# A Perceiver block on one core: butterfly weights by quarters, the first batch's k through its own scratch in two queues, 112-row loads of the later k, and a new order of SyncE's queue

**Trace summary.** The page is one execution under the profiler, slowest core; times in us unless marked ns, Lnnn a source line. Parts: engine busy times, 40 slices in busy tenths (PEclk is TensorE's granted clock), DMA queues, the critical chain, the costliest instruction groups (busy, mean ns, idle before and its releaser), DMA issues.

```text
span 274.5 us, 9295 instructions
## 1 busy us (share of the span) xinstructions
PE 235.6 (86%) x3741; PEld 154.4 (56%) x3741; DVE 207.0 (75%) x400; ACT 187.2 (68%) x391; POOL 160.6 (58%) x235
## 2 busy tenths in 40 slices
PE   6818879999965999799998999999699999998773
PEld 4615156456732765576665665666466666655462
DVE  4654736898871697588889899998699998975430
ACT  2232012898952698397987898889679889999641
POOL 5349520579782589574895595984949688500100
PEclk9977555999995799799999999999989999999998
DMA  6797984479899869997999912599942981000001
GB/s 185 201 286 220 202 231 143 136 211 293 258 186 257 204 157 248 322 265 237 201 205 255 332 42 91 129 209 225 223 133 99 378 326 49 4 2 2 2 0 45
DMA packets 30756, 49.38 MB, mean 180 GB/s; under 512 B 5335, under 2 KB 21959, under 8 KB 30199
## 3 DMA queue, kind: packets, MB, share of 16 engines
q1 hardware_dynamic: 25655, 37.57, 50.7%
q0 software_dynamic: 2624, 9.44, 11.2%
q10 hardware_dynamic: 2432, 1.74, 2.2%
HBM read 33.80 MB, written 14.94 MB: 178 GB/s over the span
## 4 chain that ended last, share of the span: by engine, by line
PE 38%; DMA 16%; DVE 11%; SPq 11%; ACT 9%; issue 8%; POOL 5%; POOLq 0%; ACTq 0%; DVEq 0%
PE ps_o L1242 12%; DVE smax L857 7%; SPq L337 7%; ACT probs L728 7%; PE ps_a L1204 6%; PE ps_c L1189 6%; DMA stage_w<-in_w_down 4%; PE ps_a L1134 4%; DMA kstack<-k_scratch 4%; PE ps_a L1126 3%; DMA ctxT<-in_ctxT 3%; DMA k_scratch<-kparts 2%; DMA cols<-in_bias_cols 1%; DMA q_scratch<-qparts 1%; SPq L353 1%
## 5 line engine op out<-in xcount | busy, mean ns | idle before, releaser
L857 DVE TENSOR_REDUCE smax<-ps_c 128x1 f32<-128x512 f32 x256 | 160.0, 683 | 35.8 <-PE ps_c L1189 35.2
L728 ACT ACTIVATE probs<-ps_a 128x512 f32<-128x512 f32 x256 | 138.9, 599 | 25.4 <-PE ps_a L1204 22.8
L1189 PE MATMUL ps_c<-kstack,qstack 64*128 64x512 bf16 (+1 forms) x256 | 85.0, 405 | 9.7 <-DMA kstack<-k_scratch 5.8
L1242 PE MATMUL ps_o<-probs,vt 128*9 128x128 f32 x2048 | 82.6, 279 | 2.6 <-ACT probs L728 1.5
L1204 PE MATMUL ps_a<-qstack,kstack 64*128 64x128 bf16 (+1 forms) x928 | 75.6, 221 | 0.8 <-DVE krest L844 0.8
L1242 PEld LDWEIGHTS ps_o<-probs,vt 128*9 128x9 f32 x2048 | 44.0, 91 | 25.7 <-ACT probs L728 8.3
L1204 PEld LDWEIGHTS ps_a<-qstack,kstack 56*128 56x128 bf16 (+1 forms) x928 | 51.4, 95 | 1.5 <-DVE krest L844 1.4
L1189 PEld LDWEIGHTS ps_c<-kstack,qstack 64*128 64x128 bf16 (+1 forms) x256 | 23.7, 95 | 46.0 <-issue 26.7
L510 POOL TENSOR_TENSOR kparts<-krest,kparts 128x512 bf16<-128x512 f32 x16 | 18.5, 1158 | 9.1 <-DVE kparts L849 8.2
L503 POOL CAST kparts<-krest 128x512 bf16<-128x512 f32 x12 | 7.4, 616 | 28.2 <-DVE krest L844 28.2
L1134 PE MATMUL ps_a<-wv_sb,ctxT 128*128 128x128 f32 x112 | 19.1, 326 | 3.8 <-issue 2.3
(11 more groups left out here) (138 smaller groups left out, 255.4 us busy)
## 6 DMA issues: line engine op xcount, KB each, us to landing
kstack<-k_scratch SPq DMA_DIRECT2D x15, 832.0 KB
k_scratch<-kparts SPq DMA_DIRECT2D x84, 128.0 KB, 4.2
stage_w<-in_w_up POOLq DMA_DIRECT2D x9, 512.0 KB, 8.2
stage_w<-in_w_down POOLq DMA_DIRECT2D x9, 512.0 KB, 7.4
ctxT<-in_ctxT SPq DMA_DIRECT2D x16, 256.0 KB, 9.0
kstack<-in_mask SPq DMA_DIRECT2D x4, 1024.0 KB, 10.6
k_scratch<-kparts ACTq DMA_DIRECT2D x12, 128.0 KB, 3.6
k_scratch<-kstack SPq DMA_DIRECT2D x4, 256.0 KB
```

The source lines that it names most:

```text
L728: nc.scalar.activation(probs[:, n % PROBS, e, h, :], ring(("key", n, e, h)), ACT.Exp).then_inc(p_ready[h], 1)
L857: nc.vector.tensor_reduce(smax[:, g % 2, e, h, c:c + 1], ps_c[:, n % 3, :], AX.X, ALU.max).then_inc(a_max, 1)
L1189: nc.tensor.matmul(ps_c[:, n % 3, :], qstack[at, p, S * b:S * b + S], kstack[at, b % 2, p, 512 * c:512 * c + 512], start=True, stop=True). ...
L1242: ins = nc.tensor.matmul(ps_o[32 * j:32 * j + DK + 1, 0:S], vt[:, b % VT, 4 * c + t, 4 * z + j, :], probs[:, n % PROBS, e, h, 128 * t:128 ...
```

**Timings so far.**

| | us |
|---|---|
| time, median of 3 runs (lowest to highest) | 279.86 (277.97 to 280.01) |
| the profiled execution: its own time | 276.31 |
| the profiled execution: span in the trace | 274.5 |
| busy: PE / PEld / DVE / ACT / POOL | 235.6 / 154.4 / 207.0 / 187.2 / 160.6 |
| mean granted clock of TensorE (share of full speed) | 0.916 |
| share of the DMA engines: q1 (SyncE) / q0 (GpSimd) / q10 (ScalarE) | 50.7% / 11.2% / 2.2% |

**Computes.**

```python
def butterfly(y, weights, dim):          # stage n pairs index i with i ^ 2**n
    for stage in range(weights.shape[0]):
        s = 2 ** stage
        yr = y.reshape(*lead, dim // (2 * s), 2, s)
        a, b = yr[..., 0, :], yr[..., 1, :]
        w = weights[stage].reshape(dim // (2 * s), s, 2, 2)
        y = stack([w[..., 0, 0] * a + w[..., 0, 1] * b,
                   w[..., 1, 0] * a + w[..., 1, 1] * b], axis=-2).reshape(*lead, dim)
    return y

x = x + cross_attention(layernorm(x), ctx, ctx, mask)   # q (4,128,128), ctx (4,2048,128)
x = x + self_attention(layernorm(x))                    # 128 x 128 per batch
h = layernorm(x) @ W_exp + b_exp                        # 128 -> 512
h = gelu(butterfly(h, up_weights, 512) + up_bias)
h = butterfly(h, down_weights, 512)
x = x + h @ W_con + b_con + down_bias
```

**Modification.** Three things are changed. The first batch's k goes to a scratch of its own (`k_first`, 32 rows, two puts a chunk in place of six) and is loaded from there by SyncE and ScalarE, two loads for each head and piece; its projection weights and bias are permuted for that, and the rows of ones are written by a memset of `kstack` alone. Later batches keep their six puts a chunk; their rows of ones shrink from 8 for each pair to 4 for each head, so that a pair's rows stand next to each other in memory, and each pair is one load of 112 contiguous rows (the last one 104). The butterfly weights of the seven lower stages are the same for four quarters of the hidden size taken apart, so `up_y` and `down_y` are kept with 32 rows of each quarter on 128 partitions for them, and four loads (two of seven stages, two of two) replace 18; between the lower and the upper stages y goes through a DRAM scratch to change its layout. SyncE's order, the quotas and the places of three projections are new.

```diff
-SLOTS, FOOT = 48, 8
+SLOTS, FOOT = 48, 4
+FIRST_LOADS = ((0, 32, 0), (32, 16, 8))
+PAIR_ROWS = 128 - SLOT_ROW[0]
...
-        QUOTA = (0, 2, 1, 2, 1, 2, 1, 2, 1, 2, 1, 2, 1, 2, 0, 0)
+        QUOTA = ((0, 0, 0), (0, 0, 1), (0, 0, 1), (0, 0, 2), (0, 0, 2), (0, 0, 1), (0, 0, 1), (0, 0, 1), (0, 0, 1), (0, 0, 2), (0, 0, 1), (0, 0, 2), (0, 0, 2), (0, 0, 2), (0, 0, 1), (0, 0, 0))
...
+        def put_k_first(eng, c, slot):
+            eng.wait_ge(*((k3_ready, c + 1) if slot == 0 else (k1_ready, c + 1)))
+            sl = slice(512 * c, 512 * c + 512)
+            src = kparts[:, 0:2, sl] if slot == 0 else kparts[:, 2:3, sl].broadcast_to([128, 2, 512])
+            eng.dma_start(k_first[8 * slot:8 * slot + 16, :, sl].rearrange("(i d) h k -> (d h) i k", i=2), src).then_inc(k_out[c], 16)
+
+        def get_k_first(eng, z, c0, c1, done, heads=(0, 1)):
+            eng.wait_ge(ones_ready, z + 1)
+            for c in range(c0, c1):
+                eng.wait_ge(k_out[c], 32)
+            for row, n, r in FIRST_LOADS:
+                for h in heads:
+                    src = k_first[r:r + n, :, 512 * c0:512 * c1].rearrange("r (z e h) k -> r z e h k", z=QUADS, e=2)
+                    at = SLOT_ROW[h] + row
+                    eng.dma_start(kstack[at:at + n, 0, 2 * z:2 * z + 2, 512 * c0:512 * c1], src[:, z, :, h, :]).then_inc(done, 16)
...
-        def get_k(eng, b, z, c0, c1, done):
-            eng.wait_ge(ones_out, 16 * (b + 1 if b < 2 else B))
-            for c in range(c0, c1):
-                eng.wait_ge(k_out[c], 96 * (b + 1))
-            src = k_scratch[b].rearrange("(p e) r k -> (e r) p k", e=2)[0:MEM_ROWS + SLOTS, 2 * z:2 * z + 2, 512 * c0:512 * c1]
-            eng.dma_start(kstack[SLOT_ROW[0]:SLOT_ROW[1] + SLOTS, b % 2, 2 * z:2 * z + 2, 512 * c0:512 * c1], src).then_inc(done, 16)
+        def get_k(eng, b, z, done):
+            if z == 0:
+                eng.wait_ge(ones_out, 16 * (b if b < 2 else B - 1))
+                for c in range(CHUNKS):
+                    eng.wait_ge(k_out[c], 32 + 96 * b)
+            mem = k_scratch[b].rearrange("h r k -> (h r) k")
+            for p in (2 * z, 2 * z + 1):
+                rows = PAIR_ROWS if p < PAIRS - 1 else 2 * MEM_ROWS
+                eng.dma_start(kstack[SLOT_ROW[0]:SLOT_ROW[0] + rows, b % 2, p, :],
+                              mem[2 * MEM_ROWS * p:2 * MEM_ROWS * p + rows, :]).then_inc(done, 16)
...
@@ SyncE's list @@
-            put_ones(sp, 0)
-            put_k(sp, 0, 0, 1)
             put_q(sp, 0, 0, 3)
-            put_k(sp, 0, 0, 2)
+            put_k_first(sp, 0, 0)
             put_q(sp, 0, 4, 2)
             put_q(sp, 0, 3, 1)
-            put_k(sp, 0, 1, 1)
-            get_k(sp, 0, 0, 0, 1, k_in_first[0])
-            put_k(sp, 0, 1, 2)
+            get_k_first(sp, 0, 0, 1, k_in_first[0], (0,))
+            put_k_first(sp, 1, 0)
             get_q(sp, 0, (0,), 0, 2, q_in_first)
-            put_k(sp, 0, 2, 1)
-            put_k(sp, 0, 2, 2)
-            put_k(sp, 0, 3, 1)
-            get_k(sp, 0, 0, 1, 2, k_in_first[1])
-            put_k(sp, 0, 3, 2)
             for c in range(2, CHUNKS):
-                get_k(sp, 0, 0, c, c + 1, k_in_first[c])
+                put_k_first(sp, c, 0)
+            for c in range(1, CHUNKS):
+                get_k_first(sp, 0, c, c + 1, k_in_first[c], (0,))
             get_q(sp, 0, (0,), 2, PAIRS, q_in[0])
-            get_k(sp, 0, 1, 0, CHUNKS, k_in[0][1])
-            for c in range(CHUNKS):
+            for c in range(2):
                 load_ctx(1, c)
-            get_k(sp, 0, 2, 0, CHUNKS, k_in[0][2])
+            get_k_first(sp, 1, 0, CHUNKS, k_in[0][1], (0,))
+            for c in range(2, CHUNKS):
+                load_ctx(1, c)
...
 @@ ScalarE's list @@
-            put_k(act_e, 0, 0, 0)
+            put_k_first(act_e, 0, 2)
             for c in range(1, CHUNKS):
                 take(("prep", 0, "k", c), K_BANK[c])
-                put_k(act_e, 0, c, 0)
+                put_k_first(act_e, c, 2)
...
+            get_k_first(act_e, 0, 0, 1, k_in_first[0], (1,))
             get_q(act_e, 0, (1,), 0, 2, q_in_first)
             for c in range(1, CHUNKS):
                 take(("prep", 0, "v", c), V_BANK[c])
+            for c in range(1, CHUNKS):
+                get_k_first(act_e, 0, c, c + 1, k_in_first[c], (1,))
             get_q(act_e, 0, (1,), 2, PAIRS, q_in[0])
+            get_k_first(act_e, 1, 0, CHUNKS, k_in[0][1], (1,))
             take_xn(1)
+            get_k_first(act_e, 2, 0, CHUNKS, k_in[0][2], (1,))
+            get_k_first(act_e, 3, 0, CHUNKS, k_in[0][3], (1,))
...
-            def load_stage(n):
-                src = w_up[n] if n < STAGES else w_down[2 * STAGES - 1 - n]
-                gp.dma_start(stage_w[:, n % 2, :], src.partition_broadcast(128)).then_inc(in_stage[n % 2], 16)
+            def load_low(turn):
+                size = LOW * HID // 2
+                gp.dma_start(stage_w[:].rearrange("p a w -> p (a w)")[:, 0:size],
+                             w_low[turn].rearrange("q s w -> q (s w)").unsqueeze(1).broadcast_to([HB, 32, size])).then_inc(in_low, 16)
+            def load_high(turn):
+                gp.dma_start(stage_w[:].rearrange("p s w -> p (s w)"), w_high[turn].rearrange("s w -> (s w)").partition_broadcast(128)).then_inc(in_high, 16)
...
+            def save_y(n):
+                up = n == LOW
+                y = (up_y if up else down_y)[:, n % 2, :]
+                gp.wait_ge(stage_done, n)
+                if up:
+                    gp.dma_start(y_scratch[0].rearrange("q (r e) l -> (q r) (e l)", e=HB), y).then_inc(y_saved, 16)
+                    load_high(0)
...
+            def take_y(n):
+                up = n == LOW
+                y = (up_y if up else down_y)[:, n % 2, :]
+                gp.wait_ge(y_saved, 16 if up else 32)
...
 @@ TensorE, among the six waves ahead @@
+                    elif (m, e) == (2, 1):
+                        put(("prep", 1, "v", 0), V1_BANK[0])
                     elif (m, e) == (3, 0):
-                        put(("prep", 1, "v", 0), V1_BANK[0])
-                    elif (m, e) == (3, 1):
                         pe.wait_ge(v_ready, 2)
                         put(("prep", 1, "v", 1), V1_BANK[1])
```

More of the change, by code:

```diff
@@ L40, in perceiver_block @@
     HB = HID // 128
-    STAGES = w_up.shape[0]
+    LOW, HIGH = w_low.shape[2], w_high.shape[1]
+    STAGES = LOW + HIGH
     VT = 3
@@ L68, in perceiver_block @@
         identb = sb("identb", [128, 128], BF16)
-        cols = sb("cols", [128, 5])
+        cols = sb("cols", [128, 6])
         abq_s = sb("abq_s", [128, 1])
@@ L73, in perceiver_block @@
         out_bias = sb("out_bias", [128, D])
-        wq_sb, wk_sb, wv_sb, wo_sb = (sb(n, [128, D]) for n in ("wq_sb", "wk_sb", "wv_sb", "wo_sb"))
+        wq_sb, wk_sb, wkh_sb, wv_sb, wo_sb = (sb(n, [128, D]) for n in ("wq_sb", "wk_sb", "wkh_sb", "wv_sb", "wo_sb"))
         aq_sb, ak_sb, av_sb = (sb(n, [128, D]) for n in ("aq_sb", "ak_sb", "av_sb"))
@@ L295, in k_loaded, with k_bias @@
         def k_loaded(b, z):
-            return k_in[b % 2][z], 16 * (b // 2 + ((b % 2, z) != (0, 0)))
+            return k_in[b % 2][z], 32 * (b // 2 + b % 2) + (64 if b % 2 == 0 and z > 0 else 0)
+        def k_bias(b):
+            return cols[:, 1:2] if b == 0 else cols[:, 5:6]
         def ring(task):
@@ L311, in perceiver_block @@
         PIECES = [("blocks", 0)] + [("stage", n) for n in range(STAGES)] + [("row", 0)] + [("stage", n) for n in range(STAGES, 2 * STAGES)]
-        QUOTA = (0, 2, 1, 2, 1, 2, 1, 2, 1, 2, 1, 2, 1, 2, 0, 0)
+        QUOTA = ((0, 0, 0), (0, 0, 1), (0, 0, 1), (0, 0, 2), (0, 0, 2), (0, 0, 1), (0, 0, 1), (0, 0, 1), (0, 0, 1), (0, 0, 2), (0, 0, 1), (0, 0, 2), (0, 0, 2), (0, 0, 2), (0, 0, 1), (0, 0, 0))
         pieces_of, at_piece = [], 0
[L314 to L317, removed]
+        for quotas in QUOTA:
+            pieces_of.append([])
+            for quota in quotas:
+                pieces_of[-1].append(PIECES[at_piece:at_piece + quota])
+                at_piece += quota
+        assert at_piece == len(PIECES)
         def masked(eng):
@@ L373, in load_ctx, with put_chunk @@
                 sp.dma_start(ctxT[:, b % 2, sl], ctxT_in[b % B, :, sl]).then_inc(in_ctx[b % 2][c], 16)
+            def put_chunk(b, c):
+                for part in range(3):
+                    put_k(sp, b, c, part)
             sp.dma_start(x_sb[:, 0, :], x[0]).then_inc(in_x, 16)
@@ L381, in _ @@
             sp.dma_start(wv_sb[:], w_v).then_inc(in_wv, 16)
-            put_ones(sp, 0)
-            put_k(sp, 0, 0, 1)
             put_q(sp, 0, 0, 3)
-            put_k(sp, 0, 0, 2)
+            put_k_first(sp, 0, 0)
             put_q(sp, 0, 4, 2)
             put_q(sp, 0, 3, 1)
-            put_k(sp, 0, 1, 1)
-            get_k(sp, 0, 0, 0, 1, k_in_first[0])
-            put_k(sp, 0, 1, 2)
+            get_k_first(sp, 0, 0, 1, k_in_first[0], (0,))
+            put_k_first(sp, 1, 0)
             get_q(sp, 0, (0,), 0, 2, q_in_first)
```

(206 more changed lines are left out.)

39 lines of the change are left out of this document (19 added, 20 removed).

**Outcome.** Change in run time: +7.2%.

| | before | after |
|---|---|---|
| time, median of 10 runs (lowest to highest), us | 278.17 (272.68 to 281.79) | 294.61 (291.17 to 297.6) |
| ratio after to before, 95% interval | | 1.072 (1.063 to 1.081) |
| span of the profiled execution, us | 274.5 | 294.2 |
| busy PE / DVE / ACT / POOL, us | 235.6 / 207.0 / 187.2 / 160.6 | 235.0 / 208.3 / 187.9 / 147.2 |
| moved by GpSimd's DMA queue, MB | 9.44 | 4.99 |

The changed kernel is slower by 7%. (The ratio leaves disturbed runs out, so it is not quite the quotient of the medians.) The engines do the same work as before, and the bytes fell as planned; the time went into waiting.

What follows compares the result with a forecast made beforehand. VectorE was taken to set the pace, busy 207.0 of 274.5 us, so its idle time could be won: 4 us early, 6 between 70 and 120 us, 3 near 178, together 13; 279.9 - 13 = 267 us, range 260 to 276.

Steps and rivals of the forecast that it cites:

- Weight traffic of 9.4 MB falls to about 4, so the DMA is calmer: Butterfly weight loads: traffic cut from 9.4 MB to about 4 MB, plus 1 MB for moving y, leaving a calmer DMA.
- The 6 us of VectorE's idle time counted from the calmer DMA between 70 and 120 us: VectorE, 70 to 120 us: fewer weight bytes and earlier puts win back 6 of 16.3 us idle.
- The missing wait for weights near 178 us gives 3 us: GpSimd near 178 us: no more wait for a 512 KB weight broadcast of 11.89 us, worth 3 us.
- Context issued some 3 us earlier gives 4 us: Second batch's context load, 27 to 40 us: issued some 3 us earlier, 4 of 5.2 us idle back.
- the idle time of that stretch that the prediction meant to get back: VectorE, 27 to 40 us: busy 7.83 of 13 us, with 4 of the 5.2 us idle to come back.
- The way to slower that I named: First batch's chunks all stored before loads, GpSimd waiting in order for y: 4 us net later, 284 us; slower 0.07.
- its other 9 us: The 6 us of idle time between 70 and 120 us and the 3 us from the wait near 178 us.

**Why the prediction was wrong.**

The prediction was 267 us; the kernel took 294.61.

**The main cause.** The changed kernel loads the weights of the seven lower butterfly stages in one DMA of 896 KB whose source has four quarters outermost, each broadcast to 32 partitions. That DMA ran on about four of the 16 DMA engines: in the stall from 75 to 85 us, with the kernel otherwise nearly at rest, the mean share of the engines was 0.23 to 0.26, at 76 to 77 GB/s, and the load took a median of 21.0 us where a load of 1 MB broadcast straight to 128 partitions took 9.3. The Trainium skill says as much in "DMA: Bandwidth & Descriptors", section "Rules for kernel authors": an outermost dim of fewer than 16 confines a whole DMA to at most that many engines; the trace agrees, with 0.23 to 0.26 beside 4/16. With one quarter broadcast to all 128 partitions, as many bytes in the same place (the other three quarters' weights left out), the load took 5.8 us and the kernel 268.16 us; the first load's packets took as long as before, but sixteen and not four of them were under way for most of the time. With four loads of one quarter each, it was 4.7 us each and 271.99 us. Both kernels are faster than the kernel before (ratios 0.967 and 0.977, with intervals that end at 0.984 and 0.991), so this one access pattern accounts for the whole loss, and it hid a gain.

**How 896 KB cost some 20 us.** In two ways. The first load went out as SyncE put the last of the second batch's k. That put, 128 KB, took 16.21 us in place of 5.16 with the load spread; the loads of k wait for it, TensorE waited 14.1 us for them, and no engine worked from 80 to 85 us. The second load, at 203.57 us, took 23.41 us, to 226.98, and y's way back from memory, behind it on the same queue, 22.7 us; GpSimd, which waits for both, stood in program order before the next butterfly stage for 19.1 us, until 228.99, and TensorE 11.2 us for the maxima that GpSimd splits after it. By the start of these splits the kernel fell back 11.7 us net at the first place and 17.0 us at the second.

**"Weight traffic of 9.4 MB falls to about 4, so the DMA is calmer" is the step that failed.** The bytes were right (9.44 to 4.99 MB on that queue, y included). I took a load's cost to go by its bytes, and did not ask over how many engines its shape would spread. The 6 us of VectorE's idle time counted from the calmer DMA between 70 and 120 us became a loss: that idle time rose from 16.3 to 25.2 us. The term was also too large by itself. With the load in four parts, and GpSimd's wait for `up_y` moved, the idle time was 14.0 us, so 2.3 us came back and not 6; and from 70 to 100 us the DMA share was then 1.05, above the 0.98 and 0.79 of the kernel before. Fewer bytes in all did not make the DMA calmer in that stretch.

**"The missing wait for weights near 178 us gives 3 us" failed too, for another reason.** The wait did not go missing. The upper stages' weights are now one load of 1 MB, issued only when the stage before is done; it went out at 182.39 us and took 11.36 us, and GpSimd waited 3.7 us for it, as long as it had waited for one stage's weights before. With the lower stages' load spread it still waited 3.1 to 5.8 us. The next load of weights brought the wait of 19.1 us.

**"Context issued some 3 us earlier gives 4 us" came out.** It was issued at 21.50 us in place of 26.98 and took 7.10 us in place of 8.46, and the first group's maxima were split 4.4 us earlier. VectorE's busy time from 27 to 40 us did not rise (7.79 after 7.83 us): the work moved forward as a whole, and the gain shows in the times of the splits, not as the idle time of that stretch that the prediction meant to get back. No run tests this step alone.

**The way to slower that I named was half right.** I named GpSimd's in-order waits, but for y's way through memory, and priced them with the late first loads at 4 us net. GpSimd's wait of 19.1 us did end with y, some 2 us after the weights had landed, but y was slow only because of the load ahead of it: it came back in 3.7 us, and not 22.7, with one quarter broadcast to all 128 partitions. What cost the time was the weights. That the first batch's chunks 1 to 3 must all be stored before they are loaded did not hold up the first maxima, which came 4.4 us earlier.

**A longest wait isn't a cause.** GpSimd's wait for `up_y`, 27.7 us, tops its list of waits. Taken away alone it left the kernel at 292.34 us, since TensorE then waited 14.9 us for the k load. With the weights spread as well the kernel took 268.22 us, a ratio of 0.955 to the kernel before, beside 0.977 with the weights spread alone: the place of that wait may be worth some 4 us once the slow load is gone, but the two intervals just touch, so that stays open.

**That 268.22 us lies near the predicted 267 is in part luck.** The profile of that kernel has the first group's maxima 5.0 us earlier than before and the 13th's 5.8 us, and the two spans, 269.3 and 274.5 us, differ by 5.2: what the profiles show of the gain was won at the start, where the prediction counted 4 us. Of its other 9 us, 2.3 came back between 70 and 120 us and none near 178. Where the rest of the gain in the medians comes from is not shown.

**What to carry to other kernels.**

Before a few large loads replace many small ones, look at the outermost size of each load's source (the only side varied here): four quarters in front gave this one about four DMA engines, and 896 KB cost 21.0 us and not 5.8. A mean DMA share near 4/16 while everything waits is the sign of it; the mean over the span (6.4% for this queue) shows nothing. An engine that does side work between duties that others wait for should wait for each load only where it is used: with one such wait moved, the fourth group's maxima were split at 79.48 us in place of 100.50, though the time hardly fell while the slow load stayed.

**What I had not expected of the hardware.**

A transfer confined to a few DMA engines also slows transfers of other queues that are spread over all 16: the put of 128 KB took 16.21 us beside the confined load, and 5.16 and 5.35 us when as many bytes were spread. Just before the load began, sixteen packets of the puts, at times a few more, were under way at once. From 75 to 81 us, in the stall, 53 packets of 1 KB from the put's queue and 57 of 7 KB from the load's were started, nearly in turn; a small one took a median of 0.05 us and a large one 0.32, so the put's last packets went at the pace of the load's. A load that spreads, and so takes more of every engine for a short time, disturbed its neighbours less than one that left most of the engines idle.
